# Cross-attention: the weighed values of two heads in column halves of TensorE's array, the sums of exponentials added on GpSimd

## Chip, core, metric

One Trainium2 chip, one core. The metric is device time of the whole program in microseconds: 4041.8 us, the median of three runs (4040.86 to 4047.03).

## What is computed

One decoder layer on x of 16 x 224 x 512: causal self-attention, cross-attention to a context of 16 x 750 x 512, and a quantised feed-forward, each added to x. The change lies in the cross-attention, with 16 query heads of 64 in 4 key groups:

```python
q = rmsnorm((latent @ wq.T).reshape(B, S_q, H, D), q_norm_w)     # H = 16, D = 64, S_q = 224
k = rmsnorm((inputs @ wk.T).reshape(B, S_kv, HK, D), k_norm_w)   # HK = 4, S_kv = 750
v = (inputs @ wv.T).reshape(B, S_kv, HK, D)
scores = jnp.einsum('bkgqd,bksd->bkgqs', q, k)
attn = jax.nn.softmax(scores.astype(jnp.float32), axis=-1)
out = jnp.einsum('bkgqs,bksd->bkgqd', attn, v) ... @ wo.T
```

## The kernel before

Five stages run one after another: self-attention, the projection of the queries, cross-attention (lines 941 to 1513, from about 1239 to 3075 us of the profile), and the two parts of the feed-forward.

**Tiling of the cross-attention.** Each of 16 batches is worked in U = 8 units; unit u is heads 2u and 2u+1, side by side in the free axis (2 x 224 = 448 columns), and both use key group j = u // 2. The 750 keys are CT = 6 tiles of CW = 125. In the text below, the slot of unit u is the stretch in which its scores are made. The steps of a unit, by their letters in ORDER (line 1051):

- m0 to m3 (L1239, of the *next* unit): rough scores of 112 queries with all 750 keys, into the one buffer max_bank; VectorE takes the negated maximum of each (L1424). Each m waits until VectorE has read the one before (max_done).
- x (L1246, next unit): the four maxima are spread over the rows by one matmul after the fourth maximum; VectorE writes them beside the queries (L1429, L1431), and shift_done lets the unit's scores begin.
- s0 to s5 (L1256, L1257): scores of one key tile, keys in the partitions, already less the maximum; ScalarE takes the exponential (L1332) into one of RING = 4 buffers, once that buffer's last reader has counted ring_used.
- w0 to w5 (L1268): values times exponentials. The stationary operand is [values, ones] of 128 columns, so 64 rows of the result are the weighed values and 64 rows, all the same, the sum of exponentials; for odd j the two halves change places. The operands are plain float32, and each such matmul is two instructions on TensorE. w0 to w2 stand in the unit's own slot, w3 to w5 in the next.
- n0 to n2: the quotient of the unit before. ScalarE makes exp(-ln(sum)) (L1340, L1341); VectorE mends it and multiplies (L1441, L1442, L1444); ScalarE and VectorE split the result in a high and a low part (L1346, L1449). All of it on 64 partitions x 448.
- p0 to p5: places for one piece each of other work, by the table PIECES (line 1029): kv (projection of a context tile: 12 matmuls, then copies on ScalarE, a square and the next tile's low part on GpSimd, L1490 and L1496), kt and qt (four transposes each, then ScalarE and VectorE make high and low parts), wo (the output product, 24 matmuls), and km, kr, ks (key norms; on VectorE, with kr partly on ScalarE, nothing on TensorE).

The order is one list for all engines: each engine walks ORDER and does its share of each step, first in, first out.

```python
PIECES = [[("kt", 3), ("kt", 4), None, None, ("kt", 5), ("wo", 0)],
          [("wo", 1), None, None, None, None, ("kv", 0)],
          [("km", 0), ("qt", 6), ("kv", 1), None, ("km", 1), ("kv", 2)],
          [("km", 2), ("qt", 7), None, None, ("kv", 3), None],
          [("km", 3), None, ("qt", 0), ("kv", 4), ("km", 4), ("kv", 5)],
          [("km", 5), ("kr", 0), ("ks", 0), ("ks", 1), ("ks", 2), ("qt", 1)],
          [("kt", 0), ("kt", 1), None, ("kt", 2), None, ("qt", 2)],
          [("qt", 3), ("qt", 4), None, ("qt", 5), None, None]]
ORDER = ("m0 s0 p0 w3 s1 m1 p1 w4 s2 m2 w5 n0 p2 "
         "s3 m3 n1 w0 p3 s4 x s5 w1 n2 p4 w2 p5").split()
```

(Each row of PIECES is a slot, 0 to 7; its entries are p0 to p5.) The self-attention has a product of the same kind that is already worked in column quarters: lines 475 and 478 weigh the values of four heads of 32, each into its own 32 partitions of the bank, in plain float32; lines 455 to 480 show it.

Of the kernel before, what the change touches and what calls it, by code (L numbers as in the profile page):

```python
# [940 lines left out]
def cross_attention(nc, ident, ctx_t, qn, x1, wkv_t, wo_t, norm_w, x2, NB=BATCH):  # L941
# [14 lines left out]
    with semaphores(nc) as new_semaphore, ExitStack() as ctx:  # L956
# [9 lines left out]
        RING = 4  # L966
# [17 lines left out]
        v = sb("v", [CW, CT, 2, 3, XD])  # L984
# [34 lines left out]
        ring_used = sem("ring_used")  # L1019
# [31 lines left out]
        ORDER = ("m0 s0 p0 w3 s1 m1 p1 w4 s2 m2 w5 n0 p2 "  # L1051
                 "s3 m3 n1 w0 p3 s4 x s5 w1 n2 p4 w2 p5").split()
# [14 lines left out]
        def walk(b, u, front, back, do):  # L1067
# [3 lines left out]
            for o in ORDER:  # L1071
# [19 lines left out]
                elif kind == "n" or (kind == "w" and n >= CT - 3):  # L1091
# [1329 lines left out]
```

## Time and profile before

| | us |
|---|---|
| median of three runs | 4041.8 |
| the profiled execution | 4043.78 |
| its span, first to last instruction | 4041.7 |
| busy: TensorE, its weight loads | 3396.4 (84%), 2469.0 (61%) |
| busy: VectorE, ScalarE, GpSimd | 2612.8 (65%), 1969.0 (49%), 555.3 (14%) |
| busy of the 1536 matmuls of L1268 | 697.1 |
| busy of the 512 maxima of L1424 | 480.3 |
| mean granted TensorE clock | 0.919 of full speed |

A matmul's recorded time holds the array's pipeline and overlaps its neighbours', so what one costs in a stream is the distance from its start to the next start; a busy TensorE is not one at its peak. The idle time of an engine costs nothing where another engine is the late one.

### The profile page before, as it was taken

To read this page: it belongs to the slowest core of one execution; us is meant where nothing else is said; L and a number is where in the kernel's file an instruction comes from. 1 tells how busy PE (TensorE), PEld (TensorE's weight loads), DVE (VectorE), ACT (ScalarE), POOL (GpSimd) and SP (SyncE) were. 2 spreads that over 40 slices of the span, in tenths; PEclk is the share of its full clock that TensorE was granted. 3 is DMA by queue.
4 is the path that set the end of the run, shared out by engine and by line. 5 is a ranking of instruction groups with operands and counts; after the bars stand their busy time and mean duration, and the time that the engine had idled before them with its cause. 6 is when DMAs were issued, how large, how long until landed. Compare 5 with 4: busy or idle time off the path is not lost. (4 is left out here: it accounts for less than half of the span.)

```text
span 4041.7 us, 55012 instructions
## 1 busy us (share of the span) xinstructions
PE 3396.4 (84%) x15392; PEld 2469.0 (61%) x15392; DVE 2612.8 (65%) x4511; ACT 1969.0 (49%) x4273; POOL 555.3 (14%) x526
## 2 busy tenths in 40 slices
PE   2788778786894999999999999999994799992399
PEld 2666666665673666666666666666652688772287
DVE  5666666664663766666666666666676665777853
ACT  2444444443453544444444455444443333776763
POOL 2222222221241110111000011011100110000000
PEclk9888888887896999999999999999996899996699
DMA  1000000000333111111111111111103445678874
GB/s 56 19 28 14 28 28 27 28 14 23 112 122 87 32 37 40 42 35 42 40 40 35 40 31 41 34 42 36 42 16 140 154 147 184 242 276 314 307 256 161
DMA packets 289056, 342.82 MB, mean 85 GB/s; under 512 B 137760, under 2 KB 162336, under 8 KB 287776
## 3 DMA queue, kind: packets, MB, share of 16 engines
q1 hardware_dynamic: 284608, 320.40, 25.1%
q0 software_dynamic: 4320, 20.97, 1.3%
q8 instruction: 49, 0.80, 0.1%
q14 instruction: 79, 0.65, 0.1%
HBM read 228.04 MB, written 113.25 MB: 84 GB/s over the span
## 5 line engine op out<-in xcount | busy, mean ns | idle before, releaser
L1268 PE MATMUL b_pv<-b_expo,b_v 125*128 125x448 f32 x1536 | 697.1, 546 | 0.0
L1424 DVE TENSOR_REDUCE b_neg_max<-b_max 112x1 fp32r<-112x750 f32 x512 | 480.3, 938 | 326.1 <-PE b_max L1239 320.1
L1332 ACT ACTIVATE b_expo<-b_score 125x448 f32<-125x448 f32 x768 | 415.1, 541 | 543.2 <-PE b_score L1257 410.6
L1256 PE MATMUL b_score<-b_qs,b_k_high 128*125 128x448 f32 x768 | 454.9, 592 | 28.1 <-DVE b_q_max L1431 27.8
L1239 PE MATMUL b_max<-b_k_high,b_qs 128*112 128x512 f32 (+1 forms) x1024 | 293.8, 368 | 14.5 <-DVE b_neg_max L1424 14.0
L1268 PEld LDWEIGHTS b_pv<-b_expo,b_v 125*128 125x128 f32 x1536 | 260.1, 192 | 64.0 <-issue 29.0
L1257 PE MATMUL b_score<-b_q_max,b_k_low 68*125 68x448 f32 x768 | 285.2, 371 | 0.0
L532 ACT ACTIVATE a_prob<-a_prob,a_neg_max 112x112 f32<-112x112 f32 (+1 forms) x512 | 215.4, 422 | 123.2 <-DVE a_neg_max L644 123.2
L67 PE MATMUL d_prod<-f_wd_high,f_d_ot_high 128*128 128x512 f32 x336 | 132.8, 395 | 139.2 <-DVE f_d_ot_low L2323 139.2
L1256 PEld LDWEIGHTS b_score<-b_qs,b_k_high 128*125 128x125 f32 x768 | 144.4, 188 | 149.4 <-issue 115.0
L1239 PEld LDWEIGHTS b_max<-b_k_high,b_qs 128*112 128x112 f32 x1024 | 168.2, 180 | 93.6 <-DVE b_neg_max L1424 47.3
L698 POOL TENSOR_TENSOR a_prob<-a_prob,a_inv_total 112x448 f32<-112x448 f32 (+1 forms) x128 | 164.6, 1307 | 421.4 <-DVE a_inv_total L649 421.4
L67 PE MATMUL b_piece<-b_wkv_high,b_cpair_high 128*125 128x512 f32 x384 | 184.1, 480 | 40.6 <-POOL b_cpair_low L1490 37.5
L541 ACT ACTIVATE a_early<-a_turn 112x448 f32<-112x448 f32 x128 | 69.5, 544 | 267.2 <-PE a_turn L461 266.7
L1257 PEld LDWEIGHTS b_score<-b_q_max,b_k_low 68*125 68x125 f32 x768 | 146.5, 191 | 86.8 <-issue 84.6
L1490 POOL TENSOR_TENSOR b_cpair_low<-b_craw,b_cpair_high 128x500 fp32r<-128x500 f32 x96 | 121.8, 1275 | 545.9 <-ACT b_cpair_high L1296 544.9
L1496 POOL TENSOR_TENSOR b_square<-b_kv 125x256 f32<-125x256 f32 x96 | 60.0, 625 | 989.9 <-ACT b_kv L1303 989.9
L1907 ACT ACTIVATE f_g_out<-g_prod 128x512 f32<-128x512 f32 x168 | 99.9, 595 | 175.5 <-PE g_prod L69 174.3
L67 PE MATMUL a_shared<-a_wqkv_high,a_xnt_high 128*112 128x512 f32 x384 | 159.1, 414 | 7.7 <-DVE a_rot_b L603 5.6
L67 PE MATMUL a_score<-a_kpad_high,a_qt_high 128*112 128x448 f32 x192 | 94.8, 494 | 81.8 <-DVE a_kpad_low L621 81.8
L1303 ACT ACTIVATE b_kv<-b_piece 125x512 f32<-125x512 f32 x96 | 57.3, 597 | 217.1 <-PE b_piece L69 217.1
L67 PEld LDWEIGHTS d_prod<-f_wd_high,f_d_ot_high 128*128 128x128 f32 x336 | 63.4, 189 | 157.1 <-DVE f_d_ot_low L2323 144.5
(296 smaller groups left out, 8580.8 us busy)
## 6 DMA issues: line engine op xcount, KB each, us to landing
b_q<-qn SPq DMA_DIRECT2D x512, 56.0 KB, 2.0
b_craw<-in_ctx_t_dram SPq DMA_DIRECT2D x96, 250.0 KB, 2.7
gate<-f_g_out SPq DMA_DIRECT2D x84, 256.0 KB, 2.0
f_g_in<-gate SPq DMA_DIRECT2D x42, 512.0 KB, 4.0
up<-f_g_out SPq DMA_DIRECT2D x84, 256.0 KB, 2.3
f_o_u<-up SPq DMA_DIRECT2D x42, 512.0 KB, 9.1
f_d_p<-gated SPq DMA_DIRECT2D x72, 256.0 KB, 4.3
f_d_u<-up SPq DMA_DIRECT2D x72, 256.0 KB, 4.7
```

What stands on the lines that cost most here:

```text
L67: pe.matmul(out, sh, mh, start=start, stop=False)
L532: act.activation(prob[g][:, h, c], prob[g][:, h, c], ACT.Exp, bias=neg_max[:, q, h:h + 1], scale=SCALE, accum_out=total[:, q, h:h + 1]).th ...
L541: act.activation(early[:, 2 * n:2 * n + 2, :], bank[0:TQ, 0:2 * SEQ].rearrange("p (h k) -> p h k", h=2), ACT.Copy).then_inc(early_done, 1)
L698: pool.tensor_tensor(pr[:, :, c0:c1], pr[:, :, c0:c1], inv_total[:, q, :, None].broadcast_to([TQ, GH, c1 - c0]), ALU.mult).then_inc(prob_d ...
L1239: m = pe.matmul(max_bank[0:TQ, c0:c1], qs[:, h, q * TQ:(q + 1) * TQ], k_high[:, j, c0:c1], start=True, stop=True)
L1256: pe.matmul(bank, k_high[:, j, cols], qs[:, 2 * u:2 * u + 2, :].rearrange("p h t -> p (h t)"), start=True, stop=False)
L1257: pe.matmul(bank, k_low[:, j, cols], q_max[u % 2][:, :, :].rearrange("p h t -> p (h t)"), start=False, stop=True).then_inc(score_done, 1)
L1268: pe.matmul(pv_bank[u % 2][:, 0:2 * SEQ], v[:, t, j // 2, pair_, :].rearrange("p a d -> p (a d)"), expo[place(u, t)][:, :], start=t == 0, ...
L1332: act.activation(expo[place(u, t)][:, :], score_bank[t % 2][0:CW, 0:2 * SEQ], ACT.Exp).then_inc(exp_done, 1)
L1424: dve.tensor_reduce(neg_max[:, s:s + 1], max_bank[0:TQ, 0:CTX], AX.X, ALU.max, negate=True).then_inc(max_done, 1)
L1490: pool.tensor_tensor(cpair[n % 2][1][:, :, :], craw[n % 2][:, :, :], bits(cpair[n % 2][0][:, :, :]), ALU.subtract).then_inc(c_low, 1)
L1907: act.activation(out[n % 4][:, :], prod_bank[n % 4][:, :], ACT.Copy).then_inc(copied, 1)
```

## The change

The values and the sums are made apart.

- v holds the values alone, and w multiplies them in two matmuls of 64 stationary columns and 224 moving ones: head 2u into partitions 0 to 63 of the bank, head 2u+1 into 64 to 127.
- GpSimd adds the six buffers of exponentials of a unit (steps a1 to a5, each 125 x 448); a5 stands in the next slot after m0.
- A new step z multiplies that sum with a tile of ones, again in two column halves, and gives the sums beside the values in the same bank. n0 waits for it (total_done).
- The quotient's operations work on 128 partitions x 224 instead of 64 x 448.
- RING is 8. An exponential waits for ring_used and for summed_done of the buffer's last use.
- ORDER changes: w3, w4, w5 and z stand together, and so do w0, w1, w2.
- The rows of the cross-attention's wo are laid out in their plain order.

```diff
-        RING = 4
+        RING = 8
-        v = sb("v", [CW, CT, 2, 3, XD])
+        v = sb("v", [CW, CT, KVH, XD])
+        ones = sb("ones", [CW, XD])
+        summed = [sb(f"summed{i}", [CW, 2 * SEQ]) for i in range(2)]
-        recip = sb("recip", [P, 2 * SEQ])
-        excess = sb("excess", [P, 2 * SEQ])
-        attn = sb("attn", [P, 2 * SEQ])
+        recip = sb("recip", [P, SEQ])
+        excess = sb("excess", [P, SEQ])
+        attn = sb("attn", [P, SEQ])
-        ORDER = ("m0 s0 p0 w3 s1 m1 p1 w4 s2 m2 w5 n0 p2 "
-                 "s3 m3 n1 w0 p3 s4 x s5 w1 n2 p4 w2 p5").split()
+        ORDER = ("m0 a5 s0 p0 s1 m1 w3 w4 w5 z0 p1 s2 a1 m2 n0 p2 "
+                 "s3 a2 m3 n1 p3 s4 a3 x s5 a4 w0 w1 w2 n2 p4 p5").split()
+        def summed_to(b, u, t):
+            return at(b, 5 * U, 5 * u + max(t, 1))
...
                 if t == 0:
                     wait(pe, attn_done, at(b, U, u - 1))
-                pair_ = slice(0, 2) if j % 2 == 0 else slice(1, 3)
-                pe.matmul(pv_bank[u % 2][:, 0:2 * SEQ], v[:, t, j // 2, pair_, :].rearrange("p a d -> p (a d)"),
-                          expo[place(u, t)][:, :], start=t == 0, stop=t == CT - 1).then_inc(ring_used, 1)
+                for h in range(2):
+                    m = pe.matmul(pv_bank[u % 2][h * XD:(h + 1) * XD, 0:SEQ], v[:, t, j, :],
+                                  expo[place(u, t)][:, h * SEQ:(h + 1) * SEQ], start=t == 0, stop=t == CT - 1)
+                m.then_inc(ring_used, 1)
+
+            def add_up(b, u, _):
+                pe.wait_ge(summed_done, summed_to(b, u, CT - 1))
+                for h in range(2):
+                    m = pe.matmul(pv_bank[u % 2][h * XD:(h + 1) * XD, SEQ:2 * SEQ], ones[:, :],
+                                  summed[u % 2][:, h * SEQ:(h + 1) * SEQ], start=True, stop=True)
+                m.then_inc(total_done, 1)
...
-                wait(act, ring_used, at(b, 48, i - 3))
+                if not (isinstance(b, int) and b == 0 and i < RING):
+                    act.wait_ge(ring_used, at(b, 48, i - RING + 1))
+                    act.wait_ge(summed_done, summed_to(b, (i - RING) // CT, (i - RING) % CT))
...
-                    act.wait_ge(ring_used, at(b, 48, 6 * u + 6))
+                    act.wait_ge(total_done, at(b, U, u + 1))
                     wait(act, attn_done, at(b, U, u))
-                    own.done(act.activation(recip[sums, :], pv_bank[u % 2][sums, 0:2 * SEQ], ACT.Ln))
-                    act.activation(recip[sums, :], recip[sums, :], ACT.Exp, scale=-1.0).then_inc(recip_done, 1)
+                    own.done(act.activation(recip[:, :], pv_bank[u % 2][:, SEQ:2 * SEQ], ACT.Ln))
+                    act.activation(recip[:, :], recip[:, :], ACT.Exp, scale=-1.0).then_inc(recip_done, 1)
...
-                    own.done(dve.tensor_tensor(excess[sums, :], bank[sums, 0:2 * SEQ], recip[sums, :], ALU.mult))
-                    own.done(dve.scalar_tensor_tensor(excess[out, :], excess[sums, :], -2.0, recip[sums, :], ALU.add, ALU.mult))
+                    own.done(dve.tensor_tensor(excess[:, :], bank[:, SEQ:2 * SEQ], recip[:, :], ALU.mult))
+                    own.done(dve.scalar_tensor_tensor(excess[:, :], excess[:, :], -2.0, recip[:, :], ALU.add, ALU.mult))
...
+            def add_exponentials(b, u, t):
+                pool.wait_ge(exp_done, at(b, 48, 6 * u + t + 1))
+                if t == 1:
+                    wait(pool, total_done, at(b, U, u - 1))
+                    first_, second = expo[place(u, 0)], expo[place(u, 1)]
+                else:
+                    pool.wait_ge(summed_done, summed_to(b, u, t - 1))
+                    first_, second = summed[u % 2], expo[place(u, t)]
+                pool.tensor_tensor(summed[u % 2][:, :], first_[:, :], second[:, :], ALU.add).then_inc(summed_done, 1)
```

## Rows read from the trace of the kernel before

**Rows 1.** Busy time of the engines, cross-attention's steady stretch (start:end, length, engines, clock, DMA).
```profile
1400.00:2900.00 1500.00, 1440.61 (x5901) 967.46 (x5900) 994.24 (x1492) 733.64 (x1362) 152.24 (x162) 0.99 0.15 39
```

**Rows 2.** The same view, one batch's slots 1, 3 and 6.
```profile
1975.17:1992.63 17.46, 17.46 (x70) 11.89 (x69) 8.44 (x12) 4.96 (x9) 0.00 (x0) 1.00 0.23 66
...
2007.43:2019.09 11.66, 11.66 (x50) 8.03 (x49) 8.29 (x12) 6.58 (x13) 1.83 (x2) 1.00 0.16 35
...
2044.55:2059.39 14.84, 12.64 (x52) 8.08 (x51) 12.15 (x19) 7.57 (x14) 0.00 (x0) 0.88 0.18 50
```

**Rows 3.** Timeline of TensorE, slot 1 (start us, length us, instructions).
```profile
1984.24 0.60 PE L1239 MATMUL b_max<-b_k_high,b_qs 128*112 128x512 f32 x2
1984.67 0.92 PE L1268 MATMUL b_pv<-b_expo,b_v 125*128 125x448 f32 x2
1985.08 0.71 PE L1256 MATMUL b_score<-b_qs,b_k_high 128*125 128x448 f32 x1
1985.63 0.37 PE L1257 MATMUL b_score<-b_q_max,b_k_low 68*125 68x448 f32 x1
1985.87 0.61 PE L1239 MATMUL b_max<-b_k_high,b_qs 128*112 128x512 f32 x2
...
1987.58 0.36 PE L1246 MATMUL b_piece<-b_eye,b_neg_max 112*4 112x448 f32 x1
1987.83 0.46 PE L1256 MATMUL b_score<-b_qs,b_k_high 128*125 128x448 f32 x1
...
1988.34 1.67 PE L1268 MATMUL b_pv<-b_expo,b_v 125*128 125x448 f32 x4
1989.50 0.74 PE L67 MATMUL b_piece<-b_wkv_high,b_cpair_high 128*125 128x512 f32 x1
1990.07 0.39 PE L68 MATMUL b_piece<-b_wkv_high,b_cpair_low 128*125 128x512 f32 x1
```

**Rows 4.** Timeline of VectorE, the same slot.
```profile
1984.88 0.94 DVE L1424 TENSOR_REDUCE b_neg_max<-b_max 112x1 fp32r<-112x750 f32 x1 [0.69 <-PE b_max L1239]
```

**Rows 5.** Timeline of TensorE in the self-attention, around its products in column quarters.
```profile
515.74 0.40 PE L68 MATMUL a_shared<-a_wo_high,a_attnt_low 128*112 128x512 f32 x1
515.98 0.39 PE L69 MATMUL a_shared<-a_wo_low,a_attnt_high 128*112 128x512 f32 x1
516.29 0.59 PE L475 MATMUL a_shared<-a_early,a_v 112*32 112x224 f32 x8
516.70 0.38 PE L478 MATMUL a_shared<-a_late,a_v 112*32 112x112 f32 x8
517.00 0.32 PE L426 MATMUL a_shared<-ident,a_qk 112*128 112x112 f32 x1
```

**Rows 6.** Timeline, all engines: after a kv piece, then around a qt piece (slot 3).
```profile
2007.20 0.40 PE L69 MATMUL b_piece<-b_wkv_low,b_cpair_high 128*125 128x512 f32 x1
...
2008.88 1.26 POOL L1490 TENSOR_TENSOR b_cpair_low<-b_craw,b_cpair_high 128x500 fp32r<-128x500 f32 x1
...
2009.70 0.55 PE L1220 MATMUL b_piece<-ident,b_q 112*128 112x112 f32 x4
...
2010.87 0.63 DVE L1417 TENSOR_TENSOR b_qs<-b_piece,b_qs 64x448 fp32r<-64x448 f32 x1
```

**Rows 7.** GpSimd's element-wise work: by line and shape, then L1490 and L1496 (min/median/max ns).
```profile
L698 POOL TENSOR_TENSOR a_prob<-a_prob,a_inv_total 112x448 f32<-112x448 f32 x64 | 59.7, 933 | 421.4 <-DVE a_inv_total L649 421.4
...
L1490 POOL TENSOR_TENSOR b_cpair_low<-b_craw,b_cpair_high x96: 1232/1257/1415, 1244.1 to 2915.3; 128x500 fp32r<-128x500 f32 x96
...
L1496 POOL TENSOR_TENSOR b_square<-b_kv x96: 612/612/697, 1251.4 to 2930.1; 125x256 f32<-125x256 f32 x96
```

**Rows 8.** VectorE's and ScalarE's work on 64 x 448 and on 128 x 224.
```profile
L1442 DVE SCALAR_TENSOR_TENSOR b_excess<-b_excess,b_recip x128: 618/620/678, 1316.3 to 3057.9; 64x448 f32<-64x448 f32 x128
...
L661 DVE TENSOR_TENSOR a_attnt_low<-a_shared,a_attnt_high 128x224 fp32r<-128x224 f32 x64 | 24.7, 387 | 31.0 <-ACT a_attnt_high L547 31.0
...
L547 ACT ACTIVATE a_attnt_high<-a_shared 128x224 fp32r<-128x224 f32 x64 | 22.6, 354 | 60.4 <-PE a_shared L478 60.4
```

More of the change, by code:

```diff
@@ L1018, in cross_attention @@
         score_done, exp_done = sem("score_done"), sem("exp_done")
-        ring_used = sem("ring_used")
+        ring_used, summed_done, total_done = sem("ring_used"), sem("summed_done"), sem("total_done")
         recip_done, attn_done, attn_high, attn_low = (
@@ L1090, in walk @@
                         do[kind](*next_unit, n)
-                elif kind == "n" or (kind == "w" and n >= CT - 3):
+                elif kind in "nz" or (kind == "w" and n >= CT - 3) or (kind == "a" and n == CT - 1):
                     if u or back:
@@ L1111, in place @@
             return (CT * u + t) % RING
-        def rows(j):
-            halves = slice(0, XD), slice(XD, P)
-            return halves if j % 2 == 0 else halves[::-1]
+        def summed_to(b, u, t):
+            return at(b, 5 * U, 5 * u + max(t, 1))
         def first(do):
@@ L1282, in last @@
                     weigh_values(NB - 1, U - 1, t)
+                add_up(NB - 1, U - 1, 0)
                 for q in range(NQ):
@@ L1344, in quotients @@
                     wait(act, wo_done, at(b - 1, 2, 2))
-                    k = (j // 2) * XG + 2 * (u % 2)
-                    act.activation(attnt[0][out, k:k + 2, :], attn[out, :].rearrange("p (h t) -> p h t", h=2),
-                                   ACT.Copy).then_inc(attn_high, 1)
+                    act.activation(attnt[0][:, u, :], attn[:, :], ACT.Copy).then_inc(attn_high, 1)
             def split_values(b, half):
@@ L1351, in split_values @@
                 wait(act, ring_used, at(b - 1, 48, 24 * half + 24))
-                act.activation(v[:, :, half, 0:3:2, :], kv[:, :, 1, 2 * half:2 * half + 2, :], ACT.Copy).then_inc(v_done, 1)
+                act.activation(v[:, :, 2 * half:2 * half + 2, :], kv[:, :, 1, 2 * half:2 * half + 2, :], ACT.Copy).then_inc(v_done, 1)
             do = {"s": exponent, "n": quotients, "kv": keys_values, "kr": key_root, "kt": high_k, "qt": high_q}
@@ L1435, in quotients @@
             def quotients(b, u, part):
-                j = u // 2
-                out, sums = rows(j)
                 bank = pv_bank[u % 2]
@@ L1440, in quotients @@
                     dve.wait_ge(recip_done, at(b, U, u + 1))
-                    own.done(dve.tensor_tensor(excess[sums, :], bank[sums, 0:2 * SEQ], recip[sums, :], ALU.mult))
-                    own.done(dve.scalar_tensor_tensor(excess[out, :], excess[sums, :], -2.0, recip[sums, :], ALU.add, ALU.mult))
+                    own.done(dve.tensor_tensor(excess[:, :], bank[:, SEQ:2 * SEQ], recip[:, :], ALU.mult))
+                    own.done(dve.scalar_tensor_tensor(excess[:, :], excess[:, :], -2.0, recip[:, :], ALU.add, ALU.mult))
                     wait(dve, attn_low, at(b, U, u))
-                    dve.scalar_tensor_tensor(attn[out, :], excess[out, :], -1.0, bank[out, 0:2 * SEQ], ALU.mult,
+                    dve.scalar_tensor_tensor(attn[:, :], excess[:, :], -1.0, bank[:, 0:SEQ], ALU.mult,
                                              ALU.mult).then_inc(attn_done, 1)
@@ L1447, in quotients @@
                     dve.wait_ge(attn_high, at(b, U, u + 1))
-                    k = (j // 2) * XG + 2 * (u % 2)
-                    dve.tensor_tensor(attnt[1][out, k:k + 2, :], attn[out, :].rearrange("p (h t) -> p h t", h=2),
-                                      bits(attnt[0][out, k:k + 2, :]), ALU.subtract).then_inc(attn_low, 1)
+                    dve.tensor_tensor(attnt[1][:, u, :], attn[:, :], bits(attnt[0][:, u, :]), ALU.subtract).then_inc(attn_low, 1)
             def residual(b, q):
@@ L1465, in constants @@
             def constants():
-                dve.memset(v[:, :, :, 1, :], 1.0)
+                dve.memset(ones[:, :], 1.0)
                 dve.memset(bits(k_low[XD:KROWS, :, :]), 1.0)
@@ L1511, in front0 @@
                 first(do)
-            steps(pool, front0, slot, lambda: None)
+            steps(pool, front0, slot, lambda: add_exponentials(NB - 1, U - 1, CT - 1))
 FF = 1536
```

8 lines of the change are left out of this document (3 added, 5 removed).

## The prediction

> **What bounds the kernel now.** I read first how busy the engines are over the steady part of the cross-attention [rows 1]: TensorE 1441 of 1500 us at a granted clock of 0.99, VectorE 994. Then the same by slots [rows 2]: in slots 1 and 3 TensorE is never idle, in slot 6 it idles 2.2 us while VectorE is busy 12.15 of 14.84. So TensorE bounds most slots, VectorE's chains the others. The timeline [rows 3, 4] shows how little lies between the two. A maximum starts 0.64 us after its m, takes 0.94, and 0.05 later the next m starts: m2 to m3 is 1.63 us, m3 to x 1.71. What TensorE does meanwhile (w, s, m) fills this almost exactly. That is the thing to watch, as the new order takes the w from between the m steps.
>
> **TensorE's work.** Four instructions of L1268, then one of L67, take 1.73 us, 1988.34 to 1990.07 [rows 3]; less 0.23 for the last, one is 0.375 and a w 0.75. A slot has six: 4.50. After, a w is two heads' two passes of half the columns, 0.19 each if they came one by one. The self-attention's quarters show what happens [rows 5]: eight passes of 224 columns of L475 (four heads, two passes each) take from 516.29 to 516.70, 0.41 us, where one after the other they would take 1.5. Different column groups run together. So a w is 2 x 0.19 = 0.38, and so is z: 7 x 0.38 = 2.66. Saved: 1.84.
>
> The change between full and split array costs something [rows 5]. Into it: 515.98 to 516.29 is 0.31 where the matmul before took 0.24, and a little for weights not loaded ahead: 0.10. Out of it: 516.70 to 517.00 is 0.30, for two rounds of 112 columns at 0.095, so 0.11 of drain, and about 0.06 for weights: 0.17. There are two groups in a slot (w3 w4 w5 z, and w0 w1 w2): 0.54. TensorE's work falls by 1.30 us a slot, **10.4 a batch** of eight slots. Bounds: the change of mode free (14.7), or twice as dear (6.1).
>
> By the Trainium skill, "TensorE: Matmul & The Clock Gate" (Measured speedup vs the span model), three column tiles gave a speedup of 2.38. With that efficiency a pair would take 0.24 instead of 0.19, and the sum below would be 5 us a batch worse; rows 5 show nearly full overlap in this kernel.
>
> **The maxima.** An m that needs not wait takes 0.35 us (750 columns; 448 take 0.2), an s 0.41, and the next m may start 1.54 after it (0.09 less than in rows 3, where the m had waited and its weights came late). Between them, before and after:
> - m0 to m1: m, s0, w3, s1 = 1.92; after 1.17, wait 0.37.
> - m2 to m3: m, w5, s3 = 1.51; after 0.76, wait 0.78.
> - m3 to x: m, w0, s4 = 1.51; after 0.76, wait 0.78.
> m1 to m2 is covered by w3 to w5 and z.
>
> A piece with TensorE work at p0, p2 or p3 covers these. p0 has none in slots 2, 3, 4, 5: 4 x 0.37 = 1.5. p2 has none in 0, 1, 3, 5, 6, 7 and a short one (qt0, 0.39) in 4: 6 x 0.78 + 0.39 = 5.1. p3 has none in 0, 1, 2, 3, 5 and a short one in 6 and 7: 5 x 0.78 + 2 x 0.38 = 4.7. Together 11.3 us a batch.
>
> Some pieces make it worse, as VectorE is first in, first out. From a qt's start to the end of its low part is 1.80 us, 2009.70 to 2011.50 [rows 6]. At p1 (slots 0, 3, 6, 7) it stands ahead of the second maximum, and s2 and m2 alone no longer cover it: 1.80 + 0.94 + 0.06 = 2.80 to m3, against 0.39 + 0.41 + 0.35 + 0.41 = 1.56: a wait of 1.24 instead of 0.78, a little more for kt: 2.0 for four. The qt at p5 of slots 5 and 6 delays the first maximum of the next slot in the same way: 2 x 0.7. Key scaling in slot 5 adds 0.8 before x. Sum 4.2. What waits for maxima there were before, some 1.8, is in these figures: **13.7** remain. At each of about 16 further waits the weights come 0.09 late: **1.5**.
>
> **GpSimd.** An addition of 125 x 448 isn't in the trace. Below it stands 0.93 us (L698, one operand broadcast), above it 1.25 (L1490, 500 elements) [rows 7]; the line through L1496 (256: 0.61) and L1490 gives 1.12, which I take, the form being theirs. Five are 5.6 us a slot, beside at most 3.7 of older work: it fits. But GpSimd takes things in order, and a5 comes behind the kv piece at the end of the slot before (into slots 2, 3, 4): from the kv's last matmul to the end of the low part is 2.94 us, 2007.20 to 2010.14 [rows 6], 2.7 from when TensorE is free, plus 1.2 for a5 and its signal: 3.9 to 4.0. TensorE needs for m0, s0, s1, m1 with its wait, and w3 to w5 about 3.2. So z waits 0.75 in three slots, and hardly elsewhere: **2.4** a batch. Behind z wait s2 and all that follows. Behind a late sum ScalarE's n0 would hold the exponentials too; with 0.75 it doesn't yet. The ring of 8 is not late: its readers are the steps of a slot before.
>
> **VectorE and ScalarE.** 64 x 448 takes 0.62 us, 128 x 224 takes 0.39 on VectorE and 0.35 on ScalarE [rows 8]. Four VectorE operations of a slot fall by 0.94 together, three on ScalarE by 0.6. This counts only where TensorE waits for VectorE for other reasons (slots 0, 5, 6; in slot 6 2.2 us [rows 2]). The order of VectorE limits it there as well; I take **2.1** a batch, an estimate, bounds 0 and 4.
>
> **Contention.** GpSimd now works in every slot. Where the two meet, L1442 takes 678 ns instead of 620, and L1490 up to 1415 instead of 1257 [rows 7, 8]: **0.4** a batch, bounds 0 and, where one blocks the other wholly, the rival below.
>
> Other edits cost nothing: one more semaphore count, a memset, the layout of wo on the host, no DMA added or moved.
>
> **Sum** of a batch: -10.4 + 13.7 + 1.5 + 2.4 - 2.1 + 0.4 = +5.5 us. Sixteen: +88. The profiled execution took 4043.8 (span 4041.7), 2 above the median: 4132, and I leave that as the forecast.
>
> **Rivals.**
> - *TensorE's saving comes through.* If the maxima were covered after all, the 10.4 a batch would be gained: 4043.8 - 166 = 3878. For it: slots without idle time. Against it: a wait between m2 and m3 that follows from 0.94 us of a single-buffered maximum, on numbers of this trace. The new waits, less what VectorE gives back, are 15.9 a batch in the sum, 2.0 us a slot; the saving is 1.3 us a slot, so the change gains from the point where they are below 1.3. 13%. Near no change (waits of just 1.3): 4%.
> - *GpSimd and VectorE lock each other out.* Each VectorE operation with two inputs in SBUF (L1442, L1449, L1429's copy) would wait for the end of an addition, some 0.5 us, two of them a slot on the path that releases s0 or m0: about +5 a batch, 4212. Rows 7 and 8 show some tens of ns instead, but in few meetings. 11%. The Trainium skill, "SBUF — State Buffer" (Who interferes with whom), says that a VectorE instruction with two SBUF inputs and a GpSimd one that reads SBUF block each other fully; the recorded lengths here speak for less.
> - *The clock.* In slot 6 TensorE idles and the granted clock falls to 0.88, so for a part of it to the lower level of 1.2 GHz [rows 2]. After, TensorE idles in every slot, most in 5 to 7. What it costs there is at most 0.12 x 14.84 = 1.8 us, and about 1.5 where TensorE isn't always the late one. Two more such stretches a batch: 4180. 17%.
> - *The halves run one after the other.* 7 x 0.375 = 2.6 us a slot come back, 21 a batch, of which some 5 would fill waits: 4132 + 16 x 16 = 4388. Against rows 5. 3%.
> - The forecast: 52%.
>
> **Range.** Down: mode change free (-4.3 a batch), short additions (-0.9), no contention (-0.4): 4042 would be the floor of all at once; I take two thirds of it, 4070. Up: clock and lock-out to 4215. Outside are the saving, no change and the serial halves. A measurement can tell 0.2%, 8 us. Faster 0.13, same 0.04, slower 0.83.
>
> **What would show it.** L1268's matmuls come in pairs some 10 ns apart, and a w occupies 0.38 us. The waits of L1239 and L1246 for L1424 grow from little to over 10 us a batch, between m2 and m3 and before x above all. z waits for GpSimd's addition only in slots 2 to 4. The addition takes 1.1 to 1.25 us. A batch lasts about 118 us where it took 112.3. I would be wrong if m3 follows m2 without a wait, if GpSimd is busy over nine tenths, or if the first s of a slot waits a microsecond longer for VectorE.

## Result and the profile after

The changed kernel takes 4220.1 us (median of four, 4216.8 to 4226.5) against 4043.5 for the kernel before on the same chip: ratio 1.044, 95% interval 1.042 to 1.046, slower by 176.6 us. The forecast was 4132. The direction came, but twice the size, and the time lies 5 us above the range. The profiled execution took 4219.8 us (span 4218.1), its mean granted clock is 0.898 for 0.919. Taken from one batch's first m to the next one's, a steady batch lasts 122.9 us for 111.9: 11.0 more, sixteen of which are the 176. The forecast had 5.5.

The steady stretch of the kernel after, then slots 0 to 7 of one batch (start:end, length, busy time of TensorE, its weight loads, VectorE, ScalarE and GpSimd, clock, DMA share, GB/s):

```profile
1400.00:2900.00 1500.00, 1295.10 (x6930) 850.58 (x6931) 907.67 (x1369) 585.35 (x1249) 718.99 (x636) 0.93 0.14 35
2148.41:2167.79 19.38, 16.79 (x87) 10.98 (x86) 11.05 (x16) 7.42 (x15) 9.51 (x8) 0.91 0.20 50
2167.79:2185.39 17.60, 16.29 (x86) 11.43 (x85) 8.38 (x12) 4.18 (x9) 4.53 (x4) 1.00 0.23 65
2185.39:2200.93 15.54, 14.03 (x78) 9.73 (x77) 8.56 (x13) 6.39 (x14) 9.44 (x9) 1.00 0.21 51
2200.93:2216.25 15.32, 12.99 (x67) 8.10 (x66) 8.07 (x12) 5.56 (x12) 7.40 (x7) 0.89 0.12 27
2216.25:2231.23 14.98, 14.14 (x79) 9.77 (x78) 7.89 (x13) 5.88 (x13) 8.03 (x8) 1.00 0.07 15
2231.23:2243.01 11.78, 9.63 (x54) 5.84 (x53) 10.10 (x16) 5.11 (x12) 9.13 (x7) 0.89 0.00 0
2243.01:2259.84 16.83, 13.45 (x68) 8.20 (x66) 11.63 (x19) 6.52 (x13) 5.47 (x6) 0.77 0.16 44
2259.84:2271.30 11.46, 9.37 (x65) 6.02 (x63) 8.59 (x14) 6.84 (x15) 5.23 (x5) 1.00 0.00 0
```

TensorE, never idle in slots 1 and 3 before [rows 2], is idle in each slot now. No other engine has become the bound: VectorE is busy for 61% of the stretch, GpSimd for 48%. Everybody waits for somebody. The clock of the stretch is 0.93 where it was 0.99 [rows 1], lowest in slot 6 (0.77 for 0.88), and now below one in slots 0, 3 and 5 too.

The timeline of TensorE in slot 1 of the kernel after (start us, length us, instructions; in brackets what the engine waited for) answers to [rows 3]:

```profile
2174.97 1.35 PE L1269 MATMUL b_pv<-b_expo,b_v 125*64 125x224 f32 x12
2176.16 0.55 PE L1277 MATMUL b_pv<-b_summed,b_ones 125*64 125x224 f32 x4
2176.64 0.46 PE L1257 MATMUL b_score<-b_qs,b_k_high 128*125 128x448 f32 x1
...
2177.15 0.51 PE L1240 MATMUL b_max<-b_k_high,b_qs 128*112 128x512 f32 x2
2177.49 0.37 PE L1257 MATMUL b_score<-b_qs,b_k_high 128*125 128x448 f32 x1
2177.70 0.37 PE L1258 MATMUL b_score<-b_q_max,b_k_low 68*125 68x448 f32 x1
2178.68 0.59 PE L1240 MATMUL b_max<-b_k_high,b_qs 128*112 128x512 f32 x2 [0.61 <-DVE b_neg_max L1433]
...
2180.38 0.37 PE L1247 MATMUL b_piece<-b_eye,b_neg_max 112*4 112x448 f32 x1 [0.69 <-DVE b_neg_max L1433]
```

Three w and a z, 16 instructions, take from 2174.97 to 2176.64. Singly listed, the two halves of a pair start 7 ns apart. The second pair of a group comes 0.24 us after the first, each later one 0.183 to 0.19 us after the last: a w is 0.38 us for 0.75. The last pair starts 0.29 before s2, so 0.10 more than its pass. Then m2 to m3 is 2177.15 to 2178.68, 1.53 (forecast 1.54), m3 to x 1.70, and the m starts 0.78 after TensorE could have: that is the wait as forecast.

The waits of the kernel after between 1400 and 3000 us, 13.0 batches (engine, what waited, for whom; us in total, times, longest):

```profile
PE b_max L1240 <- DVE b_neg_max L1433: 108.8, 183, 1.2
PE b_piece L1247 <- DVE b_neg_max L1433: 55.1, 91, 1.0
PE b_score L1257 <- DVE b_q_max L1440: 22.5, 26, 2.7
PE b_pv L1277 <- POOL b_summed L1514: 18.3, 39, 0.6
```

Maxima: 163.9 / 13.0 = 12.6 us a batch. z: 1.4. The third line is the s0 of a slot that waits for VectorE, up to 2.7 us. In total these waits have not grown; before, between 1400 and 2900 us (13.4 batches), they were as long, but none was over 1.1 us:

```profile
PE b_score L1256 <- DVE b_q_max L1431: 22.3, 26, 1.1
```

What holds VectorE up stands in the engines' operations by source line (count; min/median/max ns; first and last start; shapes):

```profile
L1449 DVE SCALAR_TENSOR_TENSOR b_excess<-b_excess,b_recip x128: 391/607/1379, 1317.8 to 3234.8; 128x224 f32<-128x224 f32 x128
...
L1455 DVE TENSOR_TENSOR b_attnt_low<-b_attn,b_attnt_high x128: 391/586/1264, 1320.5 to 3236.1; 128x224 fp32r<-128x224 f32 x128
...
L1438 DVE CAST b_q_max<-b_qs x128: 374/378/1152, 1297.5 to 3222.3; 64x448 fp32r<-64x448 f32 x128
...
L1514 POOL TENSOR_TENSOR b_summed<-b_summed,b_expo x512: 1119/1138/2979, 1303.7 to 3231.8; 125x448 f32<-125x448 f32 x171
```

An addition alone takes 1.13 us (forecast 1.12) and up to 2.98. L1449 takes 0.39 alone, as forecast, but 0.61 in the median and up to 1.38; its mean between 1400 and 2900 us is 0.84.

One such meeting, VectorE's timeline of the kernel after, then GpSimd's:

```profile
1543.85 1.38 DVE L1449 SCALAR_TENSOR_TENSOR b_excess<-b_excess,b_recip 128x224 f32<-128x224 f32 x1
1545.36 0.39 DVE L1451 SCALAR_TENSOR_TENSOR b_attn<-b_excess,b_pv 128x224 f32<-128x224 f32 x1
1545.67 0.38 DVE L1438 CAST b_q_max<-b_qs 64x448 fp32r<-64x448 f32 x1
...
1546.70 0.58 DVE L1455 TENSOR_TENSOR b_attnt_low<-b_attn,b_attnt_high 128x224 fp32r<-128x224 f32 x1
```

```profile
1543.85 1.13 POOL L1514 TENSOR_TENSOR b_summed<-b_summed,b_expo 125x448 f32<-125x448 f32 x1 [0.63 <-ACT b_expo L1345]
1545.72 1.32 POOL L1514 TENSOR_TENSOR b_summed<-b_summed,b_expo 125x448 f32<-125x448 f32 x1 [0.74 <-ACT b_expo L1345]
```

L1449 starts with the addition and ends 0.25 us after it: it has done almost nothing in 1.13 us. L1455 starts during the second addition and ends 0.24 after that one. The other way round, the copy L1438 has begun 0.05 us before the second addition, and here the addition is the one held up: 1.32 us for 1.13, so that it ends 0.99 us after the copy's end at 1546.05. L1451, which reads one operand from PSUM, takes 386 to 390 ns in all 128 cases, however it lies beside an addition. This is a lock for the whole of one instruction, not a share of a bandwidth: an operation of L1449, L1455 or L1438 that begins inside an addition ends 0.24 to 0.26 us after it, whether 0.18 us of the addition or 1.13 were still to go. Only three of L1449 that began 3 to 4 ns after the start of an addition went first: they took 0.39 us, and the addition 1.39.

The kernel before shows the same, in a meeting that hides its size. Its timelines of GpSimd and of VectorE:

```profile
2001.90 1.26 POOL L1490 TENSOR_TENSOR b_cpair_low<-b_craw,b_cpair_high 128x500 fp32r<-128x500 f32 x1
```

```profile
2002.97 0.68 DVE L1442 SCALAR_TENSOR_TENSOR b_excess<-b_excess,b_recip 64x448 f32<-64x448 f32 x1
```

L1442 begins 0.19 us before L1490 ends, so the meeting could not have cost more than that. L1449 above, locked out to 1544.98, ended its own length less 0.14 after the lock was free. By that, L1442 ends at 2003.16 + 0.62 - 0.14 = 2003.64, and 2002.97 + 0.68 is 2003.65. The 58 ns of [rows 8] are a full lock over a short overlap; all 15 such meetings before overlap by 0.19 to 0.20 us.

### The profile page after: what moved, and what is told of

The parts are those of the page before. It is cut to its first block and busy times, and to the rows that moved or that the text cites. A ratio compares the mean times of both kernels' runs of the same rounds, so it can differ in the third digit from the quotient of the medians.

```text
span 4218.1 us, 61616 instructions
## 1 busy us (share of the span) xinstructions
PE 3374.4 (80%) x17440; PEld 2433.7 (58%) x17440; DVE 2608.0 (62%) x4511; ACT 1856.0 (44%) x4273; POOL 1312.4 (31%) x1166
## 5 line engine op out<-in xcount | busy, mean ns | idle before, releaser
L1514 POOL TENSOR_TENSOR b_summed<-b_summed,b_expo 125x448 f32<-125x448 f32 x512 | 622.2, 1215 | 312.5 <-ACT b_expo L1345 293.7
L1345 ACT ACTIVATE b_expo<-b_score 125x448 f32<-125x448 f32 x768 | 405.7, 540 | 511.1 <-PE b_score L1258 479.0
L1269 PE MATMUL b_pv<-b_expo,b_v 125*64 125x224 f32 x3072 | 408.7, 409 | 0.0
L1257 PE MATMUL b_score<-b_qs,b_k_high 128*125 128x448 f32 x768 | 323.7, 421 | 32.8 <-DVE b_q_max L1440 31.9
L1269 PEld LDWEIGHTS b_pv<-b_expo,b_v 125*64 125x64 f32 x3072 | 223.3, 154 | 148.8 <-issue 59.0
L1258 PE MATMUL b_score<-b_q_max,b_k_low 68*125 68x448 f32 x768 | 294.1, 383 | 0.0
L1514 POOL TENSOR_TENSOR b_summed<-b_expo 125x448 f32<-125x448 f32 x128 | 144.8, 1132 | 353.4 <-ACT b_expo L1345 353.4
L67 PE MATMUL b_piece<-b_wkv_high,b_cpair_high 128*125 128x512 f32 x384 | 159.7, 416 | 40.5 <-POOL b_cpair_low L1495 37.3
L691 POOL TENSOR_TENSOR a_qk<-a_rot_a,a_rot_b 112x512 f32<-112x512 f32 x64 | 82.7, 1292 | 274.9 <-DVE a_rot_b L603 274.9
```

The source lines that it names most:

```text
L67: pe.matmul(out, sh, mh, start=start, stop=False)
L1257: pe.matmul(bank, k_high[:, j, cols], qs[:, 2 * u:2 * u + 2, :].rearrange("p h t -> p (h t)"), start=True, stop=False)
L1258: pe.matmul(bank, k_low[:, j, cols], q_max[u % 2][:, :, :].rearrange("p h t -> p (h t)"), start=False, stop=True).then_inc(score_done, 1)
L1269: m = pe.matmul(pv_bank[u % 2][h * XD:(h + 1) * XD, 0:SEQ], v[:, t, j, :], expo[place(u, t)][:, h * SEQ:(h + 1) * SEQ], start=t == 0, stop ...
L1514: pool.tensor_tensor(summed[u % 2][:, :], first_[:, :], second[:, :], ALU.add).then_inc(summed_done, 1)
```

## Experiments

The theory after the result: the order's waits for the maxima are as forecast, and what is missing is the lock and what the waits cost in clock. The rivals: the new order costs much more than forecast; or the lock is hidden and the clock is all.

Batch is the length of a steady batch; idle is TensorE's idle time in it that a maximum ended; low is the time in it at the lower level of the granted clock (1.2 GHz), by the record of the clock; L1449 is its mean length. All in us but the last. A stretch that begins or ends a batch elsewhere moves batch by up to 0.2 and low by up to 0.5.

| kernel | time | ratio to before (95%) | batch | idle | low | L1449 ns |
|---|---|---|---|---|---|---|
| before | 4043.5 | 1 | 111.9 | 0.9 | 2.5 | 627 (L1442) |
| after | 4220.1 | 1.044 (1.042 to 1.046) | 122.9 | 12.6 | 16.4 | 838 |
| e2_order_only | 4272.1 | 1.057 (1.055 to 1.058) | 126.1 | 13.3 | 9.9 | 626 (L1442) |
| e1_spread | 4068.7 | 1.007 (1.005 to 1.008) | 113.8 | 2.1 | 8.4 | 535 |
| e4_half_max | 4063.5 | 1.006 (1.004 to 1.007) | 113.7 | 5.6 | 6.5 | 543 |
| e3_short_adds | 4099.6 | 1.014 (1.012 to 1.016) | 115.7 | 12.6 | 7.8 | 422 |
| e5_psum_quotients | 4158.0 | 1.028 (1.026 to 1.030) | 119.5 | 12.1 | 10.2 | 391 |
| e8_filler | 4173.1 | 1.031 (1.030 to 1.033) | 120.2 | 8.9 | 7.4 | 524 |
| e10_psum_filler | 4154.0 | 1.028 (1.026 to 1.029) | 118.9 | 8.5 | 7.4 | 392 |
| e6_spread_psum | 4054.4 | 1.002 (1.001 to 1.003) | 112.8 | 2.1 | 6.8 | 392 |
| e9_searched | 3972.6 | 0.982 (0.980 to 0.983) | 107.9 | 1.7 | 5.6 | 392 |
| e11_searched_sbuf | 4056.1 | 1.003 (1.002 to 1.004) | 111.4 | 1.9 | 7.1 | 997 |
| e12_before_searched | 4037.4 | 0.998 (0.997 to 0.999) | 111.4 | 1.0 | 4.3 | 620 (L1442) |
| e13_copy_on_act | 3962.4 | 0.979 (0.977 to 0.981) | 107.5 | | 6.8 | 391 |

### The order alone, in the kernel before

```diff
-        RING = 4
+        RING = 8
-        ORDER = ("m0 s0 p0 w3 s1 m1 p1 w4 s2 m2 w5 n0 p2 "
-                 "s3 m3 n1 w0 p3 s4 x s5 w1 n2 p4 w2 p5").split()
+        ORDER = ("m0 s0 p0 s1 m1 w3 w4 w5 p1 s2 m2 n0 p2 "
+                 "s3 m3 n1 p3 s4 x s5 w0 w1 w2 n2 p4 p5").split()
...
-                wait(act, ring_used, at(b, 48, i - 3))
+                wait(act, ring_used, at(b, 48, i - 7))
```

> The kernel before with the new ORDER alone (no a, no z) and 8 buffers of exponentials: full-width w, nothing added on GpSimd. Theory A: the same waits behind the maxima as in the changed kernel and no saving on TensorE: about +14 us a batch over 112.3, the whole 4250 to 4290, more if the granted clock falls. Rival (order harmless): 4043, within 10 us.

Slower by 229 us, 14.3 a batch: the forecast's maxima and late weights together were 15.2. The waits of e2_order_only, 1400 to 2900 us (11.9 batches):

```profile
PE b_max L1239 <- DVE b_neg_max L1424: 107.4, 166, 1.2
...
PE b_piece L1246 <- DVE b_neg_max L1424: 50.9, 83, 1.1
```

158.3 / 11.9 = 13.3 a batch, 12.4 more than before; the forecast had 13.7 more. TensorE's other waits for VectorE, 3.6 a batch before, are gone here, and the clock falls from 0.99 to 0.96. So that 14.3 comes near 15.2 is in part luck: the idle time in all rises by only 9.0 a batch, and the clock adds 3.7. The changed kernel gains only 52 us on e2_order_only by all else that it does; the forecast had 9.7 a batch, 155, for that. The 103 us between them are what has to be found.

### The changed kernel with the w spread out

```diff
-        ORDER = ("m0 a5 s0 p0 s1 m1 w3 w4 w5 z0 p1 s2 a1 m2 n0 p2 "
-                 "s3 a2 m3 n1 p3 s4 a3 x s5 a4 w0 w1 w2 n2 p4 p5").split()
+        ORDER = ("m0 a5 s0 p0 w3 s1 m1 p1 w4 s2 a1 m2 w5 z0 n0 p2 "
+                 "s3 a2 m3 n1 w0 p3 s4 a3 x s5 a4 w1 n2 p4 w2 p5").split()
```

> The changed kernel, with the w steps spread between the m steps as before (m0 a5 s0 p0 w3 s1 m1 p1 w4 s2 a1 m2 w5 z0 ...). Theory A (the waits behind the maxima come from standing the w together): the waits for the maxima go back by some 12 us a batch, while four more changes of the array's mode a slot cost 4 x 0.27 x 8 = 8.6 us of TensorE's work, partly in what were waits. A batch takes 110 to 113 us against 122.9, the whole 4030 to 4080. Rival (the order is harmless, the loss comes from GpSimd or the mode changes): slower than the changed kernel, 4220 + 16 x 8.6 = 4360.

-151 us, 9.5 a batch, although a slot now has six groups of column halves instead of two, each with its change of mode. Still 25 us slower than before, with a w that costs half.

### A maximum over half the keys

```diff
-                dve.tensor_reduce(neg_max[:, s:s + 1], max_bank[0:TQ, 0:CTX], AX.X, ALU.max, negate=True).then_inc(max_done, 1)
+                dve.tensor_reduce(neg_max[:, s:s + 1], max_bank[0:TQ, 0:CTX // 2], AX.X, ALU.max, negate=True).then_inc(max_done, 1)
```

> The changed kernel with VectorE's maximum taken over the first 375 keys only (half of the reduction is left out; the shift of the exponentials is then another one): L1433 takes 0.55 us instead of 0.94. Theory A: each wait for a maximum gets 0.4 us shorter, 16 waits a batch: 6 to 7 us a batch, more with the clock: 4080 to 4115. Rival (TensorE doesn't wait for the maxima): under 20 us gained, 4200.

The second half of the keys is left out of each maximum. The maximum and the waits of e4_half_max (by source line; waits 1400 to 2900 us, 13.2 batches):

```profile
L1433 DVE TENSOR_REDUCE b_neg_max<-b_max x512: 527/548/550, 1285.0 to 3062.4; 112x1 fp32r<-112x375 f32 x171
```

```profile
PE b_max L1240 <- DVE b_neg_max L1433: 50.1, 92, 0.8
PE b_piece L1247 <- DVE b_neg_max L1433: 23.8, 66, 0.7
```

-157 us, 9.8 a batch, more than expected. The waits for maxima fall by 7.0 a batch, but those for z and of s0 grow, so that the idle time in all falls by only 3.8. The larger part is the clock: the low time falls by 9.9 us a batch, and by the granted clock that is 4.8 us of TensorE's busy time. So a wait cost more than its length.

### Additions of 8 columns

```diff
+                for s_ in summed:
+                    dve.memset(s_[:, :], 1.0)
...
-                pool.tensor_tensor(summed[u % 2][:, :], first_[:, :], second[:, :], ALU.add).then_inc(summed_done, 1)
+                pool.tensor_tensor(summed[u % 2][:, 0:8], first_[:, 0:8], second[:, 0:8], ALU.add).then_inc(summed_done, 1)
```

> The changed kernel with GpSimd's additions cut to 8 columns; the rest of the sums stays at a constant. This leaves out nearly all of the summing, and with it what GpSimd's time and its meetings with VectorE cost. Theory B (VectorE and GpSimd lock each other out when both read two operands in SBUF; recorded L1449 rises from 391 to as much as 1379 ns): L1449 and L1455 fall to 0.39 us, z waits no more, a batch loses 6 to 8 us, the whole 4100 to 4130. Rival (contention is small, as I forecast): only z's waits go, 2.4 us a batch, 4180. If the clock alone is the cause of what I missed: 4170 to 4180.

This kernel leaves out 440 of the 448 columns of every addition, and its sums are not those that the softmax needs. L1449 in e3_short_adds, 1400 to 2900 us (13.0 batches), then the s0 that wait for VectorE:

```profile
L1449 DVE SCALAR_TENSOR_TENSOR b_excess<-b_excess,b_recip x104: 391/393/607, 1401.5 to 2895.9; 128x224 f32<-128x224 f32 x104
```

```profile
PE b_score L1257 <- DVE b_q_max L1440: 6.5, 20, 0.5
```

-120.5 us, 7.5 a batch, with the idle time for maxima unchanged at 12.6. Of this 1.4 are the waits of z. The other 6.1 are what full additions cost elsewhere: 1.1 are waits of s0, 0.5 a batch for 1.6, and about 4.2 are the clock, by the sums further down. The forecast without its z and contention terms is 4087; this kernel takes 4100.

### The quotient kept in PSUM

L1449 and L1455 then read one operand from PSUM and one from SBUF; the additions stay whole.

```diff
-                    wait(pe, attn_done, at(b, U, u - 1))
+                    wait(pe, attn_low, at(b, U, u - 1))
...
-                    act.activation(attnt[0][:, u, :], attn[:, :], ACT.Copy).then_inc(attn_high, 1)
+                    act.activation(attnt[0][:, u, :], pv_bank[u % 2][:, 0:SEQ], ACT.Copy).then_inc(attn_high, 1)
...
-                    own.done(dve.tensor_tensor(excess[:, :], bank[:, SEQ:2 * SEQ], recip[:, :], ALU.mult))
-                    own.done(dve.scalar_tensor_tensor(excess[:, :], excess[:, :], -2.0, recip[:, :], ALU.add, ALU.mult))
+                    own.done(dve.tensor_tensor(bank[:, SEQ:2 * SEQ], bank[:, SEQ:2 * SEQ], recip[:, :], ALU.mult))
+                    own.done(dve.scalar_tensor_tensor(excess[:, :], bank[:, SEQ:2 * SEQ], -2.0, recip[:, :], ALU.add, ALU.mult))
...
-                    dve.scalar_tensor_tensor(attn[:, :], excess[:, :], -1.0, bank[:, 0:SEQ], ALU.mult,
+                    dve.scalar_tensor_tensor(bank[:, 0:SEQ], excess[:, :], -1.0, bank[:, 0:SEQ], ALU.mult,
...
-                    dve.tensor_tensor(attnt[1][:, u, :], attn[:, :], bits(attnt[0][:, u, :]), ALU.subtract).then_inc(attn_low, 1)
+                    dve.tensor_tensor(attnt[1][:, u, :], pv_bank[u % 2][:, 0:SEQ], bits(attnt[0][:, u, :]), ALU.subtract).then_inc(attn_low, 1)
```

> The changed kernel with the quotient's steps kept in the PSUM bank, so that L1449 and L1455 have only one operand in SBUF; same work, all additions whole. Theory B (two operands in SBUF against GpSimd's reads): both fall to about 0.39 us (recorded up to 1379 and 1264 ns now), the additions to about 1.13; the copy of the queries and the key scaling still meet them. 40 to 60 us less than the changed kernel: 4160 to 4180. Rival (the additions slow whatever VectorE does, or their cost is z's wait alone): no change, 4220.

The quotient and the copy of the queries in e5_psum_quotients, by source line:

```profile
L1449 DVE SCALAR_TENSOR_TENSOR b_excess<-b_pv,b_recip x128: 391/391/393, 1317.4 to 3171.5; 128x224 f32<-128x224 f32 x128
...
L1438 DVE CAST b_q_max<-b_qs x128: 374/452/1324, 1297.1 to 3159.4; 64x448 fp32r<-64x448 f32 x128
```

-62 us. All 128 of L1449 take 391 to 393 ns beside the same additions: with one of their two operands in SBUF and the other in PSUM there is no lock at all. The copy L1438, from SBUF to SBUF, is still held up and has grown from 471 to 629 ns in the mean, as if it met the additions in the quotient's place. The waits of s0 for it are 28.8 us in 12.6 batches, 2.3 a batch for 1.7, and TensorE's idle time in all is the same but for 0.2 us a batch. What this edit gave back is the clock: 0.96 for 0.93, and 3.2 of the 3.4 us a batch.

### Matmuls in place of waits

Where no piece fills p2 or p3, the first matmul of s3 or s4 is made three times.

```diff
+                spare = (t == 3 and PIECES[u][2] is None) or (t == 4 and PIECES[u][3] is None)
+                for _ in range(2 if spare else 0):
+                    pe.matmul(bank, k_high[:, j, cols], qs[:, 2 * u:2 * u + 2, :].rearrange("p h t -> p (h t)"), start=True, stop=True)
```

> The changed kernel with the first matmul of s3 made three times in slots where p2 is empty, and that of s4 where p3 has no piece: 0.4 us more work of TensorE, inside waits of 0.78, the results unchanged. Theory C (the idle time lowers the granted clock, and that costs): the 16 us a batch at the lower level get fewer and the time falls by 15 to 35 us in spite of the added work: 4185 to 4205. Rival (the clock costs nothing here, as TensorE waits anyway): no gain, 4220 to 4235.

And this together with the edit of e5_psum_quotients:

> e5 and e8 together: the changed kernel and its order, with the quotient in PSUM and the repeated score matmuls inside the waits. If the lock (62 us) and the clock (47 us) are separate causes, they add: 4220 - 109 = 4111, close to the 4132 that the forecast's sum gives without either. Rival (one brings about the other: fewer blocked steps already keep the clock up, so that e8's gain is in e5's): 4150.

The steady stretch in e8_filler, e5_psum_quotients and e10_psum_filler (columns as above):

```profile
1400.00:2900.00 1500.00, 1325.12 (x7321) 893.51 (x7319) 910.92 (x1393) 593.74 (x1272) 731.23 (x649) 0.97 0.14 36
```

```profile
1400.00:2900.00 1500.00, 1295.48 (x7133) 862.16 (x7131) 876.11 (x1400) 591.21 (x1281) 735.09 (x655) 0.96 0.14 37
```

```profile
1400.00:2900.00 1500.00, 1337.63 (x7403) 901.84 (x7399) 892.56 (x1405) 596.28 (x1285) 737.11 (x656) 0.97 0.14 37
```

TensorE has more to do in e8_filler and the kernel is 47 us faster, with the clock at 0.97 for 0.93. So the clock that the waits took down had a price. But after e5_psum_quotients the same filler gives only 4 us, less than the runs can tell from nothing (1.026 to 1.030 and 1.026 to 1.029), where 47 were expected if the two were separate. They are for the most part one loss: e5_psum_quotients alone brings the clock to 0.96.

### The lock where the order leaves no waits

e6_spread_psum is e1_spread's ORDER with e5_psum_quotients' edit.

> Both undone: w spread as in e1, the quotient in PSUM as in e5. If A and B are separate they add: 4069 less some 30 to 45: 4025 to 4040, about even with the kernel before. Rival (e1 already took what e5 takes, as the waits hid the lock): 4065.

Only -14 us on e1_spread, for -62 in the changed kernel. With the w between the m steps VectorE's delays are mostly hidden.

e9_searched has the same edit and an order that was looked for with the measured lengths, so that w, pieces and s cover each maximum:

```diff
+        ORDER = ("m0 a5 w3 p0 s0 s1 m1 p1 w4 s2 a1 m2 s3 w5 z0 a2 p2 m3 n0 n1 "
+                 "s4 s5 w0 a3 w1 w2 x n2 a4 p3 p4 p5").split()
```

> The quotient in PSUM, and an order that fills each wait with w steps or scores (m0 a5 w3 p0 s0 s1 m1 p1 w4 s2 a1 m2 s3 w5 z0 a2 p2 m3 n0 n1 s4 s5 w0 a3 w1 w2 x n2 a4 p3 p4 p5). If A and B are the whole loss, TensorE's saving comes through: a batch of 105 to 108 us against 112 before, 3950 to 3990. Rival (something else, as the clock or VectorE's chains, holds the stage): above 4020.

3972.6 us, 1.8% faster than the kernel before. Two controls: the same order with the quotients in SBUF (e11_searched_sbuf), and the same order less its a and z in the kernel before with RING 8 (e12_before_searched).

> The order of e9, the quotient as the change has it (two operands in SBUF). Theory B: the lock costs about what it cost in the other pairs (62 in the changed order, 14 in the spread one), more here, as the slots have less idle time: 4000 to 4045. Rival (with the waits filled the lock hides): 3975 to 3990.

> The kernel before with the order of e9, less a and z, and 8 buffers: full-width w, no additions on GpSimd. If the gain of e9 comes from the column halves, this stays near the kernel before: 4040 to 4070. Rival (the order alone makes the gain, the halves and GpSimd give nothing): 3970 to 4000.

L1449 in e11_searched_sbuf, by source line:

```profile
L1449 DVE SCALAR_TENSOR_TENSOR b_excess<-b_excess,b_recip x128: 391/1186/1383, 1316.6 to 3061.1; 128x224 f32<-128x224 f32 x128
```

The lock costs 83 us here and would undo the whole gain: the order puts n1 beside an addition nearly every time (median 1186 ns). In this order most of it is plain waiting: TensorE idles 9.8 us a steady batch for 7.0 in e9_searched, and the clock makes 1.0. The kernel before gains only 6 us by the order. So the column halves with the sums on GpSimd are worth 65 us, 4 a batch, once the maxima are covered and the quotients in PSUM.

e13_copy_on_act is e9_searched with the copy L1438, another locked operation, moved to ScalarE:

```diff
+                pe.wait_ge(copied, at(b, U, u + 1))
...
+            def copy_queries(b, u, _):
+                wait(act, score_done, at(b, 48, 6 * (u - 1)))
+                act.activation(q_max[u % 2][0:XD, :, :], bits(qs[0:XD, 2 * u:2 * u + 2, :]), ACT.Copy).then_inc(copied, 1)
...
-            do = {"s": exponent, "n": quotients, "kv": keys_values, "kr": key_root, "kt": high_k, "qt": high_q}
+            do = {"x": copy_queries, "s": exponent, "n": quotients, "kv": keys_values, "kr": key_root, "kt": high_k, "qt": high_q}
...
-                dve.tensor_copy(q_max[u % 2][0:XD, :, :], bits(qs[0:XD, 2 * u:2 * u + 2, :]))
```

> e9 with the copy of the queries into q_max moved from VectorE to ScalarE (0.57 us there, on an engine with idle time). Theory B: that copy, 381 ns before, waits behind GpSimd's additions (mean 599 ns in e9), so VectorE gains 0.6 us a unit, worth something where it is late (slots 5, 6): 3945 to 3965. Rival (the copy is off the path): 3972, within 4.

Another -10 us: 3962.4, the best version, 2.1% under the kernel before (0.977 to 0.981; e9_searched 0.980 to 0.983, so this last step is hardly clear of the noise). Its steady stretch:

```profile
1400.00:2900.00 1500.00, 1419.33 (x7922) 952.53 (x7919) 919.84 (x1452) 735.94 (x1532) 788.89 (x724) 0.97 0.16 40
```

TensorE is busy for 95% again, VectorE for 61%.

## Why the prediction was wrong

A batch is TensorE's busy time and its idle time. Each stretch of busy time, multiplied by the clock granted in it, gives about what the same work takes at full clock; this is an estimate from the record of the clock. It fits the single rows: a pair of the w lasts 0.189 us at the upper level and 0.374 at the lower. Over twelve batches of each trace, in us a batch:

| kernel | batch | busy | the same at full clock | cost of the clock | idle |
|---|---|---|---|---|---|
| before | 111.9 | 107.4 | 106.1 | 1.3 | 4.5 |
| after | 122.9 | 106.4 | 98.4 | 8.0 | 16.5 |
| e2_order_only | 126.2 | 112.7 | 107.7 | 4.9 | 13.5 |
| e4_half_max | 113.8 | 101.2 | 97.9 | 3.2 | 12.6 |
| e3_short_adds | 115.8 | 101.9 | 98.0 | 3.9 | 13.9 |
| e5_psum_quotients | 119.5 | 103.2 | 98.4 | 4.8 | 16.3 |
| e8_filler | 120.2 | 106.2 | 102.7 | 3.5 | 14.1 |

The 11.0 us that a batch got longer are -7.7 of work, +6.7 of clock and +12.0 of idle time. By the steps of the prediction:

| step | forecast | the runs |
|---|---|---|
| TensorE's work | -10.4 | -9.4 by the rows |
| maxima | +13.7 | 12.6 for 0.9: +11.7 |
| late weights | +1.5 | 0.09 each seen; sum not separated |
| z behind a5 | +2.4 | +1.4 |
| relief of VectorE, ScalarE | -2.1 | -2.2: other waits for VectorE 1.4 in e3 for 3.6 before |
| contention | +0.4 | +1.1 as idle time (2.5 in the changed kernel for 1.4 in e3), and a share of the next line |
| clock | 0 | +6.7 |
| sum | +5.5 | 10.8 with 1.5 for the late weights; measured 11.0 |

- **The clock.** This is the step that failed: the sum puts it at nothing, and it costs 6.7 us a batch, 108 us in all, more than the whole 88 that the forecast missed. In the changed kernel 16.4 us a batch run at the lower level, for 2.5 before. The prediction had it as a rival of 3 a batch with 17%, less than half of what it came to. In the batch shown above the clock falls four times, each time close to the end of the second of two waits of 0.6 to 1.2 us that follow one another, from 0.1 us before it to 1.2 us after. Not every such pair does it: the waits of 0.61 and 0.69 in slot 1 did not. The first fall (columns as above):

```profile
2155.71:2158.54 2.83, 1.43 (x6) 0.87 (x7) 2.11 (x4) 1.10 (x3) 2.14 (x3) 1.00 0.27 61
2158.54:2161.95 3.41, 3.41 (x16) 1.64 (x16) 3.02 (x5) 0.93 (x2) 2.21 (x2) 0.50 0.00 0
```

  The price is not paid in the waits but behind them, by the work that follows at half the clock. e4_half_max, e3_short_adds, e5_psum_quotients and e8_filler each take away some waits or delays of another kind, and each brings back 3.2 to 4.8 of the 6.7.
- **Contention.** This term was mis-sized. It took the excess length of L1442 (58 ns) and L1490 as the price of a meeting, without asking how long the two had overlapped: 0.19 us, of which 0.14 cost nothing anyway. A meeting costs up to 1 us of VectorE's time. In TensorE's idle time full additions cost 1.1 a batch for 0.4; with the clock, e3_short_adds puts them at about 5.3, and e5_psum_quotients, which unlocks two of the operations, gives 3.2 of its 3.4 back through the clock. The lock-out stood beside the sum as a rival with 11% and 4212 us, and 4220 is where the kernel came out. That nearness is luck: the rival reckoned with 5 us a batch of direct waiting, and the traces show about 1. The Trainium skill, "SBUF — State Buffer" (Who interferes with whom), says that a VectorE instruction with two SBUF inputs and a GpSimd one that reads SBUF exclude each other; the trace agrees (L1449 1379 ns for 391, and 391 to 393 in all cases once one input is in PSUM).
- **TensorE's work.** 1.0 a batch too much was expected. A w is 0.38 us, as forecast. A group with its changes of mode costs 0.09 into it, 0.05 between its first two pairs, and 0.10 + 0.10 out of it: 0.34 for the 0.27 forecast, sixteen times.
- **The maxima.** Held in place, in the length of one wait and nearly in sum, by the trace after and by e2_order_only. They are the largest term, and with e1_spread, which takes 10.5 of the 12.6 away, 151 us go.
- **z.** It waits in three slots (2, 3 and 4), 39 times in 13 batches, but 0.47 us instead of 0.75.
- **The relief** has the size of the forecast, but not shown is that the shorter operations make it: in e2_order_only, where they are as long as before, the same waits are gone, so that the order alone can do it.

That the time lies only 5 us above the range is luck too: the maxima and z came out 3.0 a batch smaller than the sum had them, and this hid nearly half of what the clock cost.

Not settled: how the lock brings the clock down. TensorE's idle time is nearly the same with it and without (16.5 and 16.3 in e5_psum_quotients), so it may lie in where the waits stand, but no run varies that alone. e10_psum_filler is still 22 us above the forecast, 1.4 a batch, with the clock at 0.97. Its copies L1438 and key scalings L1410 are still locked: L1410 takes 865 ns in the mean for 678 before, and L1438 779 for 381, 8 x 0.4 + 6 x 0.2 = 4.4 us a batch of locked work. How much of it lies on the path was not tried in that order.

## What to carry to other kernels

An operation that is 58 ns longer beside another engine says nothing on the price of a meeting until it is set against the length of the overlap; if that is short, the longest possible price is the one to reckon with. When an order puts new waits on TensorE, reckon with the clock too: here it cost 6.7 us a batch beside 12.0 of idle time. And when a run gives time back, split it into busy and idle time before naming what it removed. Before work is made cheaper, list what it covers: here the w steps were the cover of the maxima, and halving them paid only in an order that put other work there. When GpSimd gets steady work on SBUF, look through VectorE's operations for those with two SBUF inputs and for copies within SBUF, and keep one operand in PSUM or move the copy to ScalarE.

## What the runs showed of the hardware

- A VectorE operation locked out by a GpSimd addition ends its own length less 0.14 us after the addition: 0.25 for 0.39, and 0.48 for 0.62. An addition that comes second is held up in the same way: 1.32 us for 1.13 beside a copy that had 0.33 still to go, and up to 2.98 in all.
- A copy from SBUF to SBUF with one input is locked out too (L1438, 374 ns alone, up to 1324), while L1451, with one input in PSUM, keeps its 0.39.
- The Trainium skill, "SBUF — State Buffer" (Who interferes with whom), names copies and casts in a mode of two ports as users of the shared pair; the lengths of L1438 agree (1152 ns in the changed kernel for 374).
- More matmuls can make a kernel faster: two spare ones ahead of s3 or s4, where no piece stood, gave 47 us back, with a clock of 0.97 for 0.93, and 4 us, within the noise, where the clock was already at 0.96.
- Two float32 matmuls on column halves run fully side by side: 0.183 to 0.19 us for a pass of 224 columns on both, 0.24 for the first of a group. At the lower level of the clock the same pass takes 0.374.
- Waits of 0.6 to 1.2 us in close succession were followed by stretches at half the clock. With the same work, a stage with 16.5 us of idle time a batch spent 16.4 us a batch there and one with 16.3 only 10.2.
